# Combining the experts' outputs: half of the tokens at a time in four banks, with the order written out

### Which function is being tuned?

```python
g = jnp.einsum('ech,ehi->eci', dispatch, gate_w)
u = jnp.einsum('ech,ehi->eci', dispatch, up_w)
expert_out = jnp.einsum('eci,eih->ech', jax.nn.silu(g) * u, down_w)
gathered = expert_out[flat_e, pos_c]
contrib = gathered * (topk_w.reshape(-1) * valid)[:, None]
output = jnp.zeros((t, h), tokens.dtype).at[tidx].add(contrib)
sg = jax.nn.silu(tokens @ shared_gate_w) * (tokens @ shared_up_w)
output = output + sg @ shared_down_w
return output.reshape(b, s, h)
```

### What does the change do?

The 4096 tokens are taken in two halves of 2048 instead of eight blocks of 512. A half has four banks of `OUT`; `SG` and `SU` get two banks each, so that all eight banks are used. For each pair VectorE makes one `hot` of 2048 columns (ring of three), and TensorE issues twelve products from it: for each of the three parts, one for each of the four banks. The products over pairs are 768 in all, as before. `HALF` is 2048 columns. There is no hardware loop any more: both halves are written out for every engine. TensorE makes the gate and up products of all four blocks of a half ahead of its pairs, with waits on `hids` that keep two blocks between writer and reader. ScalarE's four silus of the first half stand inside the splitting, one behind each of its first four steps. VectorE makes the four `hid` tiles of the first half ahead of its first `hot`; the adds to `X` of the first half and the `hid` tiles of the second stand behind the third `hot` of the second half.

```diff
     NPAIR = NE // 2
     CH = 4
     NCH = NPAIR // CH
+    NB4 = 4
+    HALF = NB4 * BLK
     BF = mybir.dt.bfloat16
     with Phase(nc, tag) as ph:
         lane = ph.sb("lane", [P, T])
-        R = 4
-        hot = ph.sb("hot", [P, R, BLK], BF)
+        R = 3
+        hot = ph.sb("hot", [P, R, HALF], BF)
         part = ph.sb("part", [P, 3, NPAIR, P], BF)
         rest = ph.sb("rest", [P, 2, NPAIR, P])
         sgw, suw, sdw = ph.sb("sgw", [P, 64]), ph.sb("suw", [P, 64]), ph.sb("sdw", [64, P])
-        gt, hid = ph.sb("gt", [64, BLK]), ph.sb("hid", [64, BLK])
-        SG, SU, OUT = ph.ps("SG", [P, 512]), ph.ps("SU", [P, 512]), ph.ps("OUT", [P, 512])
-        names = ("loaded counted g_made u_made gated hids hots used out_made trip_done "
+        gt, hid = ph.sb("gt", [64, 2, BLK]), ph.sb("hid", [64, NB4, BLK])
+        SG, SU = ph.ps("SG", [P, 2, 512]), ph.ps("SU", [P, 2, 512])
+        OUT = ph.ps("OUT", [P, NB4, 512])
+        names = ("loaded counted g_made u_made gated hids hots used out_made added "
                  "part0 part1 part2 rest1 rest2").split()
         sm = {n: ph.sem(n) for n in names}
 
             @block.tensor
             def _(pe):
                 pe.wait_ge(sm["loaded"], 48)
-                with pe.Fori(0, NBLK) as g:
-                    x = XN[:, ds(g * BLK, BLK)]
-                    pe.wait_ge(sm["trip_done"], g + 1)
-                    pe.matmul(SG[0:64, :], sgw[:, :], x, start=True, stop=True).then_inc(sm["g_made"], 1)
-                    pe.matmul(SU[0:64, :], suw[:, :], x, start=True, stop=True).then_inc(sm["u_made"], 1)
+                for h in range(2):
+                    for b in range(NB4):
+                        k = NB4 * h + b
+                        x = XN[:, k * BLK:(k + 1) * BLK]
+                        if k >= 2:
+                            pe.wait_ge(sm["hids"], k - 1)
+                        pe.matmul(SG[0:64, b % 2, :], sgw[:, :], x, start=True, stop=True).then_inc(sm["g_made"], 1)
+                        pe.matmul(SU[0:64, b % 2, :], suw[:, :], x, start=True, stop=True).then_inc(sm["u_made"], 1)
+                    if h == 1:
+                        pe.wait_ge(sm["added"], NB4)
                     for n in range(NPAIR):
-                        pe.wait_ge(sm["hots"], NPAIR * g + n + 1)
-                        if n % CH == 0:
+                        pe.wait_ge(sm["hots"], NPAIR * h + n + 1)
+                        if h == 0 and n % CH == 0:
                             pe.wait_ge(sm["part2"], n // CH + 1)
                         for k in range(3):
-                            o = pe.matmul(OUT[:, :], part[:, k, n, :], hot[:, n % R, :], start=n == 0 and k == 0, stop=False)
+                            for b in range(NB4):
+                                o = pe.matmul(OUT[:, b, :], part[:, k, n, :], hot[:, (NPAIR * h + n) % R, b * BLK:(b + 1) * BLK],
+                                              start=n == 0 and k == 0, stop=False, skip_group_check=True)
                         o.then_inc(sm["used"], 1)
-                    pe.wait_ge(sm["hids"], g + 1)
-                    pe.matmul(OUT[:, :], sdw[:, :], hid[:, :], start=False, stop=True).then_inc(sm["out_made"], 1)
+                    for b in range(NB4):
+                        pe.wait_ge(sm["hids"], NB4 * h + b + 1)
+                        pe.matmul(OUT[:, b, :], sdw[:, :], hid[:, b, :], start=False, stop=True,
+                                  skip_group_check=True).then_inc(sm["out_made"], 1)
 
             @block.scalar
             def _(act):
+                def gate(k):
+                    act.wait_ge(sm["g_made"], k + 1)
+                    if k >= 2:
+                        act.wait_ge(sm["hids"], k - 1)
+                    act.activation(gt[:, k % 2, :], SG[0:64, k % 2, :], ACT.Silu).then_inc(sm["gated"], 1)
+
                 for c in range(NCH + 2):
                     if c < NCH:
                         act.activation(chunk(part[:, 0], c), chunk(Eout, c), ACT.Copy).then_inc(sm["part0"], 1)
                     if c >= 2:
                         act.wait_ge(sm["rest2"], c - 1)
                         act.activation(chunk(part[:, 2], c - 2), chunk(rest[:, 1], c - 2), ACT.Copy).then_inc(sm["part2"], 1)
-                with act.Fori(0, NBLK) as g:
-                    act.wait_ge(sm["g_made"], g + 1)
-                    act.wait_ge(sm["trip_done"], g + 1)
-                    act.activation(gt[:, :], SG[0:64, :], ACT.Silu).then_inc(sm["gated"], 1)
+                    if c < NB4:
+                        gate(c)
+                for b in range(NB4):
+                    gate(NB4 + b)
 
             @block.vector
             def _(dve):
-                dve.sem_inc(sm["trip_done"], 1)
+                def hide(k):
+
+                    dve.wait_ge(sm["gated"], k + 1)
+                    dve.wait_ge(sm["u_made"], k + 1)
+                    if k >= NB4:
+                        dve.wait_ge(sm["out_made"], k - NB4 + 1)
+                    dve.tensor_tensor(hid[:, k % NB4, :], SU[0:64, k % 2, :], gt[:, k % 2, :], ALU.mult).then_inc(sm["hids"], 1)
+
+                def residual(k):
+                    dve.wait_ge(sm["out_made"], k + 1)
+                    at = slice(k * BLK, (k + 1) * BLK)
+                    dve.scalar_tensor_tensor(X[:, at], OUT[:, k % NB4, :], 0.5, X[:, at], ALU.mult, ALU.add).then_inc(sm["added"], 1)
+
+                for k in range(NB4):
+                    hide(k)
                 dve.wait_ge(sm["counted"], 1)
-                with dve.Fori(0, NBLK) as g:
-                    at = ds(g * BLK, BLK)
+                for h in range(2):
                     for n in range(NPAIR):
-                        if n >= R:
-                            dve.wait_ge(sm["used"], NPAIR * g + n - R + 1)
-                        else:
-                            dve.wait_ge(sm["trip_done"], g + 1)
-                        dve.tensor_scalar(hot[:, n % R, :], lane[:, at], info[:, n, 0:1], None, ALU.is_equal).then_inc(sm["hots"], 1)
-                        if n == 4:
-                            dve.wait_ge(sm["gated"], g + 1)
-                            dve.wait_ge(sm["u_made"], g + 1)
-                            dve.wait_ge(sm["trip_done"], g + 1)
-                            dve.tensor_tensor(hid[:, :], SU[0:64, :], gt[:, :], ALU.mult).then_inc(sm["hids"], 1)
-                    dve.wait_ge(sm["out_made"], g + 1)
-                    dve.scalar_tensor_tensor(X[:, at], OUT[:, :], 0.5, X[:, at], ALU.mult, ALU.add).then_inc(sm["trip_done"], 1)
-
+                        m = NPAIR * h + n
+                        if m == NPAIR + R:
+                            for k in range(NB4):
+                                residual(k)
+                            for k in range(NB4):
+                                hide(NB4 + k)
+                        if m >= R:
+                            dve.wait_ge(sm["used"], m - R + 1)
+                        dve.tensor_scalar(hot[:, m % R, :], lane[:, h * HALF:(h + 1) * HALF], info[:, n, 0:1], None,
+                                          ALU.is_equal).then_inc(sm["hots"], 1)
+                for k in range(NB4):
+                    residual(NB4 + k)
 
 
 def build(nc, a, out):
```

### What did one profiled run look like?

One profiled execution on the slowest core, in us unless ns is written; L12 is line 12 of the kernel. 1 busy time (PEld: TensorE's weight loads), 2 busy tenths in 40 slices (PEclk: granted clock), 3 DMA queues, 4 the chain that ended last, 5 costly groups with the idle time before them and its releaser, 6 DMA issues. The chain is left out here.

```text
span 6293.7 us, 111726 instructions
## 1 busy us (share of the span) xinstructions
PE 4931.9 (78%) x32011; PEld 3306.1 (53%) x32108; DVE 4393.4 (70%) x10770; ACT 3163.2 (50%) x6821; POOL 2330.4 (37%) x1587
## 2 busy tenths in 40 slices
PE   6777888777769879879978879866678648597777
PEld 5665555466646636636646536534433435343664
DVE  7998777789968748748868748748645368364774
ACT  6776888677756636637756636630111320303223
POOL 6996111099956626612236526500120000300110
PEclk9999999899989989989989989975589755698889
DMA  1000888600000000000000000000100000100000
GB/s 30 0 0 3 297 285 283 214 6 0 0 11 0 0 15 0 0 10 1 1 12 0 3 12 0 0 11 7 34 21 1 1 14 7 48 0 15 0 0 17
DMA packets 162599, 214.00 MB, mean 34 GB/s; under 512 B 54804, under 2 KB 90984, under 8 KB 162408
## 3 DMA queue, kind: packets, MB, share of 16 engines
q1 hardware_dynamic: 160360, 207.73, 10.4%
q0 software_dynamic: 2048, 4.20, 0.3%
HBM read 104.91 MB, written 106.95 MB: 34 GB/s over the span
## 5 line engine op out<-in xcount | busy, mean ns | idle before, releaser
L1844 POOL TENSOR_TENSOR l0b_S<-l0b_sim 128x1024 f32<-128x1024 f32 x256 | 494.1, 1970 | 127.8 <-ACT l0b_sim L1907 110.3
L1844 POOL TENSOR_TENSOR l0a_S<-l0a_sim 128x1024 f32<-128x1024 f32 x256 | 494.3, 1969 | 74.8 <-ACT l0a_sim L1907 56.3
L1977 DVE SCALAR_TENSOR_TENSOR l0b_w<-l0b_S,l0b_best,l0b_SG 128x1024 f32<-128x1024 f32 x256 | 311.1, 1276 | 8.7 <-ACT l0b_SG L1924 3.5
L1977 DVE SCALAR_TENSOR_TENSOR l0a_w<-l0a_S,l0a_best,l0a_SG 128x1024 f32<-128x1024 f32 x256 | 311.3, 1276 | 6.7 <-issue 2.4
L1879 PE MATMUL l0a_WT<-ident,l0a_w 128*128 128x128 f32 x2048 | 266.1, 285 | 63.6 <-DVE l0a_w L1977 58.5
L1879 PE MATMUL l0b_WT<-ident,l0b_w 128*128 128x128 f32 x2048 | 263.6, 282 | 63.0 <-DVE l0b_w L1977 57.5
L1879 PEld LDWEIGHTS l0a_WT<-ident,l0a_w 128*128 128x128 f32 x2048 | 235.8, 146 | 108.7 <-DVE l0a_w L1977 108.6
L1879 PEld LDWEIGHTS l0b_WT<-ident,l0b_w 128*128 128x128 f32 x2048 | 232.2, 145 | 109.1 <-DVE l0b_w L1977 109.0
L1924 ACT ACTIVATE l0a_SG<-l0a_S 128x1024 f32<-128x1024 f32 x256 | 260.0, 1024 | 53.2 <-DVE l0a_w L1977 48.1
L1924 ACT ACTIVATE l0b_SG<-l0b_S 128x1024 f32<-128x1024 f32 x256 | 260.0, 1024 | 51.0 <-DVE l0b_w L1977 46.1
L2291 ACT ACT_TABLE_LOAD x16 | 20.5, 1283 | 511.7 <-issue 305.4
(11 more groups left out here) (690 smaller groups left out, 14559.7 us busy)
## 6 DMA issues: line engine op xcount, KB each, us to landing
shifted_rows<-l0att_XS SPq DMA_DIRECT2D x256, 384.0 KB, 3.2
l0att_BD<-shifted_rows SPq DMA_DIRECT2D x256, 256.0 KB, 3.4
enter_raw<-L_attn_w SPq DMA_DIRECT2D x4, 512.0 KB, 6.8
token_rows<-l2ar_rows SPq DMA_DIRECT2D x32, 64.0 KB, 1.5
l2ae_wgt<-L_ffn_gate_w SPq DMA_DIRECT2D x32, 64.0 KB
l2ae_wut<-L_ffn_up_w SPq DMA_DIRECT2D x32, 64.0 KB
l2ae_wdt<-L_ffn_down_w SPq DMA_DIRECT2D x32, 64.0 KB
token_rows<-l2br_rows SPq DMA_DIRECT2D x32, 64.0 KB, 1.5
```

What stands on the lines that cost most here:

```text
L1844: pool.tensor_tensor(S[:, h, :].rearrange("p (a c) -> p a c", a=NK), a, c, ALU.add).then_inc(sm["summed"], 1)
L1977: dve.scalar_tensor_tensor(w[:, h % W_RING, :], S[:, h, :], best[:, s, h, 7:8], SG[:, h % SG_RING, :], ALU.is_ge, ALU.mult).then_inc(sm["w ...
```

### How long did it take before?

| | us |
|---|---|
| median of 3 runs | 6310.31 (6302.79 to 6322.04) |
| profiled execution, its time | 6295.77 |
| profiled execution, its span | 6293.7 |
| first `combine` (l2ac), first copy to last add | 4611.51 to 4832.03 |
| second `combine` (l2bc), first copy to last add | 5455.28 to 5676.37 |

### What was predicted before the run?

TensorE bounds the combines, and its idle time can be gained: 15.8 + 165.7 + 10.8 + 4.6 = 196.9 us against 220.5 and 221.1, saving 47.8. 6310.3 - 47.8 = 6262.5 us, range 6248 to 6284.

### Did it help?

Faster: a run takes 0.97% less time than it did.

| | before | after |
|---|---|---|
| median of 4 runs each, us (range) | 6307.07 (6302.79 to 6322.04) | 6247.68 (6241.34 to 6257.87) |
| ratio, 95% interval | | 0.9903 [0.9881, 0.9925] |
| profiled execution, us (span) | 6295.77 (6293.7) | 6241.34 (6239.2) |
| first combine, first copy to end of the last add, us | 220.5 | 195.8 |
| second combine, us | 221.1 | 195.3 |

The kernel became faster by about 1%. The time of 6247.68 us lies 0.3 us under the low end of the range that was given, 6248, and 14.8 us under the forecast of 6262.5. Of the 54.5 us by which the profiled spans differ, 50.5 lie in the two combines, where they were expected.

What follows compares the result with a forecast made beforehand.

Steps and rivals of the forecast that it cites:

- start: From a combine's first copy to its first pair product: 15.8 us; bounds 0.8 us earlier to some 2.7 us later.
- pairs: A combine's 768 products over pairs at 0.216 us each: 165.7 us, as before, with no wait falling in.
- change of halves: Between the two halves' pairs: four down products, then gate and up products of four blocks, 12 at 0.9 us: 10.8 us.
- end: After the last pairs: three down products at 0.9 us, then the last with its add, 1.9 us; 4.6 us together.
- VectorE's work costs nothing, TensorE sets the pace: In the combines VectorE runs ahead of TensorE, so its time costs nothing; only TensorE's idle time can be gained.
- The rival of a slower product: In the pairs, changing banks breaks the overlap of products and shows 98 ns weight loads: 75 us lost a combine, 6412; chance 0.04.
- A `hot` of 2048 columns in 1.29 us: VectorE's large `hot` takes 1.29 us, from 0.52 ns a column; 2.1 us was taken beside GpSimd's subtractions.
- `hid` beside GpSimd: At the start, `hid` tiles wait for GpSimd, 2.7 us; with the clock's fall 5.7 us a combine, 6274; joint chance 0.13.
- Clock at the start: TensorE's clock falls again before the pairs start, 3.0 us; with the `hid` wait 5.7 us a combine, 6274; joint chance 0.13.
- Nothing idles between the halves: At the change of halves VectorE's adds and `hid` tiles are ready about a microsecond before TensorE asks; rival 6278, chance 0.02.
- Code loading: Engines wait for the written-out code, 10.3 to 20.6 us a combine: 6283 to 6304, middle 6293; chance 0.06.
- The check from the other side: Per combine, 13.1 (stall), 3.0 (clock) and 7 x 1.4 (boundaries) saved, minus 7.4, plus 5.4 for the start: 23.9 us.

Runs made afterwards that it cites:

- four_small_hots: The changed kernel with each `hot` of 2048 columns made by four instructions of 512: combines of 203.2 and 201.7 us, timed once at 6282.27 us.
- after_again: The changed kernel unaltered, timed again beside the kernel before: 6248.1 us against 6302.15, ratio 0.9909; combines of 196.4 and 197.7 us.

### Why was the prediction right in the stage and missed the time?

**The sum of the combine.** By the prediction's own steps, in the first combine of after: start 14.7 us (15.8 was said), pairs 166.0 (165.7), change of halves 10.65 (10.8), end 4.42 (4.6); 195.8 together against 196.9. The gain in both combines, from all profiles, is 49.0 us; 47.8 was said. So the mechanism of the combine and its size were right. The one term off by more than 0.3 us is the start: the first pair product came 1.5 us behind the start of the first `hot`, not 2.1, because that tile began ahead of GpSimd's step and did not wait for it, which was the lower bound named; the remaining 0.5 us lie ahead of that `hot`, 0.3 of them in the chain of the silus, whose fourth started 12.0 us behind the first copy and not 12.3.

**The step that failed is the one from the sum to a time.** The term that was mis-sized is the time of the kernel before: the prediction took 47.8 us from 6310.31, the median of three runs, after it had seen that the profiled execution was 14.5 us lower, and wrote "I carry the difference over". All 22 timed runs of the kernel before, in four sets, have a median of 6302.5 us (6289.71 to 6322.04), so the anchor was 7.8 us too high, and the sum taken from this would have given 6302.5 − 47.8 = 6254.7. The low end was made of the same anchor: 6261 less some 10 us for the spread of a new median, set at 6248. Laid in the same way around 6254.7 it would have been 6240, with the 6247.68 inside. Of the 14.8 us between forecast and time, 7.8 are then the anchor, 1.2 the combines (49.0 for 47.8), and 5.8 stay open. That the time fell just outside the range and not just inside is chance: of its four runs two lie above 6248 and two below. The set that was timed beside them has a median of 6307.07 for the kernel before, 3.2 under the anchor, so how much of the miss one puts down to the anchor hangs on the later sets (medians of 6302.15, 6300.36 and, for two runs, 6300.84). The profiled execution, 6295.77, was a measurement of the same kernel too and pointed to a lower middle; the four values together have a median of 6306.6.

**What is not accounted for.** The 10 timed runs of after have a mean of 6249.1 us (median 6247.2), the 22 of before 6303.2: 54.1 us, with a standard error of 2.5, where the combines give 49.0. About 5 us are left, two standard errors, and the traces give no place for them. The span outside the combines is 5862.8 us in the mean of six profiles with the old block order (5852.1 to 5873.5) and 5856.5 in six with the new one (5847.6 to 5875.2); 4.2 of these 6.3 us lie ahead of the first combine, where all kernels run the same instructions and the time to the first copy goes from 4606.5 to 4626.1. Chance is enough for that, but it isn't shown to be the cause.

**Point by point.**

- *VectorE's work costs nothing, TensorE sets the pace*: right away from GpSimd's work, wrong beside it. VectorE's busy time in a combine fell from 135 to 99 us, and it waits for TensorE 58 times. But beside GpSimd four small `hot` tiles need 5.2 us a pair, not the 1.94 that the prediction gave as the other end, against 2.59 for TensorE, and 6.3 us of a combine's gain come from the larger instruction. The sum held because it had one large `hot`, at 2.1 us at most.
- *The pairs at 0.216 us a product in any bank*: right, 0.2161 with the bank changing at every product and the weight loads at 98 ns. The rival of a slower product falls.
- *A `hot` of 2048 columns in 1.29 us*: 1.286. The Trainium skill's "VectorE: DVE Perf Modes", section "The perf-mode tier table (the rule you actually need)", has 1227 ns; the measurement is 5% above it, and decides.
- *`hid` beside GpSimd*: no wait (0.68 us). The Trainium skill's "SBUF — State Buffer", section "Who interferes with whom", says that a VectorE instruction with at most one input from SBUF does not contend with GpSimd outside the two-port modes, and that `tensor_scalar` can enter these and so contend; with `SU` in PSUM the trace agrees, and by that rule the 2.7 us of this rival need not have been weighed.
- *Clock at the start*: the price of 3.0 us for a second fall was weighed as a rival, with the reason against it that the clock had held for some 5 us in the earlier trace rows. In five of the six combines it held; in one it fell, for 1.6 us of lost time. The reason was too strong: one row showed that it can hold, not that it does.
- *Nothing idles between the halves*: right, in every profile.
- *Code loading*: in a combine of the first profile, one 0.8 us wait of a weight load with no visible cause, beside other products, and none of products. The profile's queue for instructions carried 73 packets instead of 62, the written-out code. Whether the waits of the earlier trace rows are code coming in, as the prediction read them, no run tests. "Runtime: NRT & Kernel Launch" of the Trainium skill, section "Instruction fetch mechanics", calls the crossing of a block of code mostly hidden; the trace agrees.
- *The check from the other side*, 13.1 + 3.0 + 9.8: the runs split the 24.5 us otherwise: 9.2 for the silu's wait with its clock, since the pace beside GpSimd appears behind it; 6.0 for the banks; 1.3 to 2.1 for the written-out loops; 7.5 for large tiles and only two halves. The check's sum was right, since it counts the idle time of before against that of after; but its parts can't be had singly: without the silu's wait 9.2 of the 13.1 + 3.0 us come back, and more only with the large `hot`.

### What carries over to other kernels?

A stage that is rebuilt operation by operation, from the durations of its own trace, can be forecast closely (here 196.9 us against a mean of 196.1); the time to subtract from should be the middle of everything that has timed the kernel, the profiled execution too, and not a median of three. When a consumer runs in program order, one early instruction that waits for a late producer (here a silu behind a whole splitting) can cost more than the idle time that it shows: here 13.1 us, and 3.0 more by the clock that fell in it. Removing it need not give all of that back: moving that one line brought 9.2 us, of the 24.5 of the whole change. Behind a removed stall, look for the next pace: here VectorE and GpSimd in turn, which an instruction four times as large hid.

### What did the runs show of the hardware?

**VectorE and GpSimd in turn.** While both have work, a `hot` and a subtraction of GpSimd alternate. With 512 columns (0.49 us alone) the round is 1.29 us (4641.97 to 4643.26 in `four_small_hots`), with 2048 (1.29 alone) it is 2.09 (4624.09 to 4626.18 in after), beside a GpSimd step of 1.16 alone. Both rounds are the sum of the two alone less 0.36 us, so the two hardly overlap, and the larger instruction does four times the work for 1.6 times the round.

**The clock after idle time.** The moment at which the granted clock returns to 1.00 differs between combines that run the same instructions: 7 us behind the first copy in the first combine of after and 8 in `after_again`'s second; and in the idle time of some 2.6 us ahead of the pairs it held in five combines and fell in one. That moved a combine by 1 to 2.4 us here and is the largest part of what differs between its repeats.

**A hardware loop.** Its boundary cost 0.18 to 0.30 us a trip on TensorE's path in this stage (24.77 and 24.89 us to 24.59), which no step of the prediction had.
